# Attention output formed by feature from scaled probabilities, in a new loop order, with the queries' rotated sum on VectorE

## The chip, the cores and the metric

One core of a Trainium2 chip runs the whole program. The metric is the device time of one execution in microseconds, lower is better. The engines are PE (TensorE, the matmuls), DVE (VectorE), ACT (ScalarE), POOL (GpSimd) and SP, which only issues DMAs here. They run side by side, each in its own program order, and wait for each other by semaphores.

## The reference

The input `x` is (4, 1024, 128). A memory stage (a chunked recurrent memory with gates) and its layer norm make a residual `x_mid`; it is the prologue of the kernel and isn't touched. Then six layers follow, of an attention and a feed-forward part, and a last layer norm:

```python
for i in range(6):
    x = attn_layer(shift_tokens(x), Wqkv[i], q_scale[i], k_scale[i], Wo[i]) + x
    x = ffn_layer(shift_tokens(x), ln_g[i], ln_b[i], W1[i], b1[i], W2[i], b2[i]) + x

# attn_layer: 16 heads of 64; windows of 32 tokens look at themselves and the one before
q, k = l2norm(q) * qs, l2norm(k) * ksc
q = q * cos * scale + rotate_half(q) * sin * scale
k = k * cos / scale + rotate_half(k) * sin / scale
sim = where(mask, -big, einsum('bhwie,bhwje->bhwij', q, k) * 8)
out = einsum('bhwij,bhwje->bhwie', softmax(sim), v)     # then out @ Wo
# ffn_layer: layer norm, h @ W1 + b1, a * gelu(gate), @ W2 + b2
```

## The kernel before

`stream()` is one software pipeline over 192 tiles, 6 layers of 32 windows. A tile is 4 batches of 32 tokens, 128 tokens. Each engine has a `body(n)`, written out by hand in the order in which it is to work; the body takes stage after stage of the tiles n down to n-6, a stage of a later age for an earlier tile. `drive` runs it for 6 peeled steps, a loop over pairs of tiles, and 6 peeled steps at the end. So the order on every engine is fixed, and only the semaphores (`wait(engine, name, tile)`) decide when a step starts. `free(...)` waits for those who used a PSUM region before it is written anew.

Activations of 1024 columns (16 heads of 64) lie in three PSUM regions, R0, R2 and R4, and small ones in the banks b6 and b7. A tile goes through these steps, with the lines of the profile:

- POOL copies the input of the tile out of the residual XS into `xt` (L720). PE projects queries, keys and values (L402, four matmuls of 512 columns each in the two passes of float32).
- ACT squares, DVE sums (L633) and multiplies the projection by the rnorm (L643 `normed_q`, `normed_k`, from PSUM).
- POOL rotates: sin part, cos part and their sum for queries (L742, L744, L726) and keys (L724, L728, L737), each on 128 x 1024 in SBUF; L731 scales the tables of the next tile.
- PE transposes `rotated_q` and `rotated_k` (L414), ACT copies them to `queries_t` and `keys_t`; PE adds the mask and makes the scores in R4 (L496, L502).
- DVE takes the maximum and subtracts it into `probs` (L694, L697); ACT exponentiates; DVE sums (L657); PE transposes `probs`, ACT copies them to `probs_t`.
- PE makes the attention output by token (L482) in R0; DVE multiplies it by the inverse of the sum into `attn_out` (L687); PE transposes `attn_out`, ACT copies `attn_out_t`, and PE projects it by `wo` (L431). DVE adds the residual into MS (L665).
- The feed-forward part: center (L516), variance (L533), `normed_mid` (L652), gate and hidden (L464, L527), `activated` (L704), w2 (L455), and the sum into XS (L675, L677), which the next layer reads.

The values go through SBUF to `values_ring`, ordered by key, by 8 DMAs a tile from SP (`values(t, ...)`, L760); between them SP loads the weights of the next layer when their last user has passed.

Of the kernel before, what the change touches and what calls it, by code (L numbers as in the profile page):

```python
# [107 lines left out]
def load_weights(sp, e):  # L108
# [12 lines left out]
    for c, scale in ((0, e["q_scale"]), (2, e["k_scale"])):  # L121
# [8 lines left out]
    sp.dma_start(wo[:, :].rearrange("p (c n) -> p c n", n=DIM),  # L130
                 e["Wo"][0].rearrange("(c p) n -> p c n", p=P)).then_inc(e["wo_in"], 16)
# [157 lines left out]

def stream(nc, e):  # L290
# [12 lines left out]
    with ExitStack() as ctx:  # L303
        def sb(name, shape, dt=F32):
# [27 lines left out]
        attn_out = sb("attn_out", [P, INNER])  # L332
# [10 lines left out]
        names = ("buffers_cleared keys_cleared mask_in mask_issued w1_in x_copied x_ready queries_made keys_made values_made "  # L343
# [4 lines left out]
                 "values_in_sbuf values_by_key transposes_issued attn_issued attn_made attn_normed attn_transposed attn_in_sbuf attn_projected "  # L348
# [47 lines left out]
        def _(pe):  # L396
# [28 lines left out]
            def body(n, par, l=None):  # L425
                if here(n - 4, l):
                    pe.wait_ge(wo_in, loaded(n - 4))
                    free(l, ("activations_made", n - 6))
                    wait(pe, "attn_in_sbuf", n - 4, l)
                    for p in range(PAIRS):  # L430
                        mm = pe.matmul(b6[:, 384:512], wo[:, p * DIM:(p + 1) * DIM], attn_out_t[:, p, :],  # L431
                                       start=(p == 0), stop=(p == PAIRS - 1))
                    mm.then_inc(s["attn_projected"], 1)
                if here(n - 3, l):
                    pe.wait_ge(s["values_by_key"], (n - 2) * (16 * 2 * B))
                if here(n - 2, l) and par == 0:
                    pe.wait_ge(s["keys_cleared"], loaded(n - 2))
                    pe.wait_ge(s["mask_in"], layer(n - 2) * 32 + (window(n - 2) + (NW - 1)) // NW * 16 + 16)
                if here(n - 3, l):
                    free(l, ("values_in_sbuf", n - 1), ("variance_logged", n - 5), ("attn_in_sbuf", n - 4))  # L440
                    wait(pe, "exps_made", n - 3, l)
                    transposes(R2, probs[:, :, :, :].rearrange("p c a k -> p (c a k)"), "probs_transposed")
                if here(n - 2, l):
                    free(l, ("q_normed", n - 1), ("attn_normed", n - 4))
                    wait(pe, "q_rotated", n - 2, l)
                    transposes(R0, rotated_q, "q_transposed")
                if here(n - 6, l):
                    pe.wait_ge(w2_in, loaded(n - 6))
                    wait(pe, "activations_made", n - 6, l)
                    if here(n - 5, l):  # L450
                        wait(pe, "mid_normed", n - 5, l)
                    else:
                        pe.wait_ge(s["x_ready"], n - 7 + NW + 1)
                    for c in range(HC):
                        mm = pe.matmul(b7[:, 384:512], w2[:, c * DIM:(c + 1) * DIM], activated[:, c, :],  # L455
                                       start=(c == 0), stop=(c == HC - 1))
                    mm.then_inc(s["ffn_projected"], 1)
                if here(n - 5, l):
                    pe.wait_ge(s["w1_in"], loaded(n - 5))
                    if not here(n - 6, l):  # L460
                        wait(pe, "mid_normed", n - 5, l)
                    free(l, ("mid_added", n - 4), ("activations_made", n - 6))
                    for c in range(HC):
                        mm = pe.matmul(b6[:, c * P:(c + 1) * P], w1_now[:, (HC + c) * P:(HC + c + 1) * P], normed_mid[:, :],  # L464
                                       start=True, stop=True)
                    mm.then_inc(s["gate_made"], 1)
                if here(n - 2, l):
                    wait(pe, "k_rotated", n - 2, l)
                    free(l, ("probs_in_sbuf", n - 3), ("values_in_sbuf", n - 1))
                    transposes(R2, rotated_k, "k_transposed")  # L470
                if here(n - 3, l):
                    if not here(n - 2, l):
                        wait(pe, "probs_in_sbuf", n - 3, l)
                    free(l, ("q_in_sbuf", n - 2), ("q_normed", n - 1), ("attn_normed", n - 4))
                    pe.sem_inc(s["attn_issued"], 1)
                    for p in range(PAIRS):
                        for a in range(2):
                            q = slice(64 * a, 64 * a + 64)
                            o = a * (INNER // 2) + p * DH
                            for b in range(B):  # L480
                                t = slice(b * WIN, (b + 1) * WIN)
                                mm = pe.matmul(R0[t, o:o + DH], probs_t[q, p, t], values_ring[q, b, p * DH:(p + 1) * DH],  # L482
                                               start=True, stop=True)
                    mm.then_inc(s["attn_made"], 1)
                if here(n - 2, l):
                    mask = mask_now[:, :] if par == 0 else maskb[:, 2 * HS:3 * HS]
                    free(l, ("k_normed", n - 1), ("maxima_subtracted", n - 3))
                    if not here(n - 3, l):
                        wait(pe, "q_in_sbuf", n - 2, l)
                    wait(pe, "k_in_sbuf", n - 2, l)  # L490
# [14 lines left out]
                if here(n - 3, l):  # L505
                    if not here(n - 2, l):
                        wait(pe, "probs_in_sbuf", n - 3, l)
                    wait(pe, "attn_normed", n - 3, l)
                    transposes(R2, attn_out, "attn_transposed")
                if here(n - 4, l):  # L510
                    if l or n - 6 >= 0:
                        pe.wait_ge(s["x_ready"], n - 6 + NW + 1)
                    else:
                        free(l, ("mid_normed", n - 5))
# [3 lines left out]
                if here(n, l):  # L518
                    pe.wait_ge(wqkv_in, loaded(n))
                    wait(pe, "x_copied", n, l)  # L520
                    if not here(n - 3, l):
                        free(l, ("q_in_sbuf", n - 2), ("q_normed", n - 1))
                    project(n, par, 0, R0, "queries_made")
                if here(n - 5, l):
                    wait(pe, "gelu_made", n - 5, l)
# [18 lines left out]
        def _(act):  # L544
# [9 lines left out]
            def body(n, par, l=None):  # L554
                if here(n, l):
                    wait(act, "queries_made", n, l)
                    wait(act, "q_summed", n - 1, l)
                    act.activation(q_squares[:, :], R0[:, :], ACT.Square).then_inc(s["q_squared"], 1)  # L558
                if here(n - 4, l):
                    wait(act, "variance_made", n - 4, l)  # L560
                    act.activation(log_var[:, :], R2[:, 0:P], ACT.Ln, bias=eps[:, 0:1], scale=1.0 / DIM).then_inc(s["variance_logged"], 1)
                    wait(act, "variance_logged", n - 4, l)
                    wait(act, "mid_normed", n - 5, l)
                    act.activation(rstd[:, :], log_var[:, :], ACT.Exp, scale=-0.5).then_inc(s["rstd_ready"], 1)
# [16 lines left out]
                if here(n - 2, l):  # L581
# [1222 lines left out]
```

## Time and profile before

| what | value |
|---|---|
| median of 3 runs | 3440.88 us (3437.19 to 3441.13) |
| profiled execution | 3446.39 us, span 3444.6 us |
| busy: PE, PEld, DVE, ACT, POOL | 3236.4, 2429.2, 2553.1, 2661.5, 2975.1 us |
| instructions | 176715 |

The span is from the first to the last instruction of the profiled execution. PEld is the load of weights into the array, which overlaps the matmuls. A busy share is a mean over the prologue, the loop and the finish, so the loop has to be looked at by itself. The granted clock is TensorE's, 1.00 being the higher of its two levels (2.4 GHz).

### The profile page before, as it was taken

To read this page: it belongs to the slowest core of one execution; us is meant where nothing else is said; L and a number is where in the kernel's file an instruction comes from. 1 tells how busy PE (TensorE), PEld (TensorE's weight loads), DVE (VectorE), ACT (ScalarE), POOL (GpSimd) and SP (SyncE) were. 2 spreads that over 40 slices of the span, in tenths; PEclk is the share of its full clock that TensorE was granted. 3 is DMA by queue.
4 is the path that set the end of the run, shared out by engine and by line. 5 is a ranking of instruction groups with operands and counts; after the bars stand their busy time and mean duration, and the time that the engine had idled before them with its cause. 6 is when DMAs were issued, how large, how long until landed. Compare 5 with 4: busy or idle time off the path is not lost. (4 is left out here: it accounts for less than half of the span.)

```text
span 3444.6 us, 176715 instructions
## 1 busy us (share of the span) xinstructions
PE 3236.4 (94%) x74436; PEld 2429.2 (71%) x74436; DVE 2553.1 (74%) x4323; ACT 2661.5 (77%) x4315; POOL 2975.1 (86%) x1748
## 2 busy tenths in 40 slices
PE   4684899999999999999999999999999999999994
PEld 2463577777777777777777777777777777777773
DVE  6555577777777777777777777777777777777766
ACT  4444578888888888888888888888888888888873
POOL 1335789999999999999999999999999999999981
PEclk9556899999999999999999999999999999999996
DMA  0300111111211111211112111112111112111111
GB/s 28 119 7 25 46 30 32 36 31 37 71 37 30 37 30 46 62 37 30 37 30 62 46 36 31 36 32 73 35 34 33 34 34 55 34 33 35 32 32 55
DMA packets 96151, 137.78 MB, mean 40 GB/s; under 512 B 31840, under 2 KB 41312, under 8 KB 94816
## 3 DMA queue, kind: packets, MB, share of 16 engines
q1 hardware_dynamic: 95520, 136.98, 15.5%
q8 instruction: 37, 0.61, 0.1%
q14 instruction: 18, 0.15, 0.0%
q10 hardware_dynamic: 576, 0.05, 0.0%
HBM read 28.66 MB, written 4.19 MB: 10 GB/s over the span
## 5 line engine op out<-in xcount | busy, mean ns | idle before, releaser
L402 PE MATMUL R<-wqkv,xt 128*128 (+1 forms) x2304 | 1064.8, 599 | 13.2 <-POOL xt L720 13.2
L402 PEld LDWEIGHTS R<-wqkv,xt 128*128 128x128 f32 x2304 | 412.7, 192 | 391.3 <-issue 383.2
L742 POOL TENSOR_TENSOR rotated_q<-normed_q,scaled_tables 128x1024 f32<-128x1024 f32 x192 | 453.8, 2363 | 150.1 <-PE R L414 141.3
L744 POOL TENSOR_TENSOR normed_q<-normed_q,scaled_tables 128x1024 f32<-128x1024 f32 x192 | 455.0, 2370 | 15.1
L728 POOL TENSOR_TENSOR normed_k<-normed_k,scaled_tables 128x1024 f32<-128x1024 f32 x192 | 455.4, 2372 | 0.0
L737 POOL TENSOR_TENSOR rotated_k<-rotated_k,normed_k 128x1024 f32<-128x1024 f32 x192 | 454.2, 2366 | 0.1
L726 POOL TENSOR_TENSOR rotated_q<-rotated_q,normed_q 128x1024 f32<-128x1024 f32 x192 | 452.8, 2358 | 0.0
L724 POOL TENSOR_TENSOR rotated_k<-normed_k,scaled_tables 128x1024 f32<-128x1024 f32 x192 | 452.8, 2358 | 0.0
L431 PEld LDWEIGHTS b<-attn_out_t,wo 128*128 128x128 f32 x3072 | 376.2, 193 | 93.2 <-issue 93.2
L584 ACT ACTIVATE probs_t<-R 128x1024 f32<-128x1024 f32 x192 | 196.5, 1024 | 264.7 <-PE R L414 264.7
L431 PE MATMUL b<-attn_out_t,wo 128*128 128x128 f32 x3072 | 377.6, 277 | 2.1 <-issue 2.1
L694 DVE TENSOR_REDUCE row_max<-R 128x16 f32<-128x1024 f32 x192 | 235.1, 1224 | 160.9 <-PE R L502 154.3
L502 PE MATMUL R<-keys_t,queries_t 64*32 64x64 f32 x24576 | 335.6, 227 | 10.0 <-issue 10.0
L704 DVE SCALAR_TENSOR_TENSOR activated<-b,b1c,gate_gelu 128x128 f32<-128x128 f32 x576 | 166.6, 345 | 237.4 <-PE b L527 237.4
L502 PEld LDWEIGHTS R<-keys_t,queries_t 64*32 64x32 f32 x24576 | 292.4, 105 | 65.6 <-issue 54.9
L482 PE MATMUL R<-values_ring,probs_t 64*32 64x64 f32 x24576 | 286.6, 226 | 5.7 <-issue 5.4
L558 ACT ACTIVATE q_squares<-R 128x1024 f32<-128x1024 f32 x192 | 196.5, 1023 | 117.6 <-PE R L402 117.6
L687 DVE TENSOR_TENSOR attn_out<-R,inv_prob_sum 128x1024 f32<-128x1024 f32 x192 | 235.0, 1224 | 53.1 <-PE R L482 53.0
L482 PEld LDWEIGHTS R<-values_ring,probs_t 64*32 64x32 f32 x24576 | 254.9, 105 | 19.4 <-issue 6.3
L603 ACT ACT_TABLE_LOAD x192 | 246.3, 1283 | 3.4
L596 ACT ACT_TABLE_LOAD x192 | 246.3, 1283 | 3.4
L633 DVE TENSOR_REDUCE q_sums<-q_squares 128x16 f32<-128x1024 f32 x192 | 232.0, 1208 | 20.5 <-ACT q_squares L558 20.5
(272 smaller groups left out, 6773.6 us busy)
## 6 DMA issues: line engine op xcount, KB each, us to landing
values_ring<-values_raw SPq DMA_DIRECT2D x1536, 64.0 KB
wqkv<-in_Wqkv SPq DMA_DIRECT2D x6, 1536.0 KB, 6.8
MS<-in_hidden SPq DMA_DIRECT2D x2, 2048.0 KB, 8.5
wo<-in_Wo SPq DMA_DIRECT2D x6, 512.0 KB, 4.0
keys_t<-in_zeros SPq DMA_DIRECT2D x5, 512.0 KB, 4.2
w<-in_W SPq DMA_DIRECT2D x1, 2304.0 KB, 14.0
tab<-in_rotary SPq DMA_DIRECT2D x1, 2048.0 KB, 16.6
x_mid<-MS SPq DMA_DIRECT2D x8, 256.0 KB, 2.0
```

Of the source, the lines that this page charges most:

```text
L402: mm = pe.matmul(region[:, 512 * h:512 * h + 512], x_tile[:, par, :], wf[:, bass.ds(o, 512)], start=True, stop=True)
L431: mm = pe.matmul(b6[:, 384:512], wo[:, p * DIM:(p + 1) * DIM], attn_out_t[:, p, :], start=(p == 0), stop=(p == PAIRS - 1))
L482: mm = pe.matmul(R0[t, o:o + DH], probs_t[q, p, t], values_ring[q, b, p * DH:(p + 1) * DH], start=True, stop=True)
L502: mm = pe.matmul(R4[t, a * HS + p * K2:a * HS + (p + 1) * K2], queries_t[q, p, t], keys_t[q, :, p, t], start=False, stop=True, skip_group_ ...
L596: act.preload_act_table_set(GELU)
L603: act.preload_act_table_set(LN_EXP)
L724: pool.tensor_tensor(Q4(rotated_k[:, :]), swapped(normed_k[:, :]), table(tp, 3), ALU.mult).then_inc(s["k_sin"], 1)
L726: pool.tensor_tensor(rotated_q[:, :], rotated_q[:, :], normed_q[:, :], ALU.add).then_inc(s["q_rotated"], 1)
L728: pool.tensor_tensor(Q4(normed_k[:, :]), Q4(normed_k[:, :]), table(tp, 2), ALU.mult).then_inc(s["k_cos"], 1)
L737: pool.tensor_tensor(rotated_k[:, :], rotated_k[:, :], normed_k[:, :], ALU.add).then_inc(s["k_rotated"], 1)
L742: pool.tensor_tensor(Q4(rotated_q[:, :]), swapped(normed_q[:, :]), table(par, 1), ALU.mult).then_inc(s["q_sin"], 1)
L744: pool.tensor_tensor(Q4(normed_q[:, :]), Q4(normed_q[:, :]), table(par, 0), ALU.mult).then_inc(s["q_cos"], 1)
```

## The change

The attention output is now formed by feature: the values are the loaded weights and the transposed probabilities move, so that the result stands in R2 with the features on the partitions. It needs no transposes, and ACT copies it to `attn_out_t` as it is. The inverse sums can no longer be applied to it by row; they are applied to `probs` in SBUF before its transposes, in place, by DVE (L696 of the new kernel). Two heads of different parity land in the two partition halves, so the rows of `wo` are loaded in another order, by four DMAs (`wo_parts`). The sum of the rotated queries goes from POOL (L726) to DVE (L661 of the new kernel). All engines' bodies have a new order, with the feed-forward stages one tile later on some engines; `w1_now` is loaded in two halves with a semaphore each.

```diff
-                    for p in range(PAIRS):
-                        for a in range(2):
-                            q = slice(64 * a, 64 * a + 64)
-                            o = a * (INNER // 2) + p * DH
-                            for b in range(B):
-                                t = slice(b * WIN, (b + 1) * WIN)
-                                mm = pe.matmul(R0[t, o:o + DH], probs_t[q, p, t], values_ring[q, b, p * DH:(p + 1) * DH],
-                                               start=True, stop=True)
-                    mm.then_inc(s["attn_made"], 1)
...
-                    transposes(R2, attn_out, "attn_transposed")
...
+                    for j in range(PAIRS // 2):
+                        for b in range(B):
+                            t = slice(b * WIN, (b + 1) * WIN)
+                            o = j * P + b * WIN
+                            for p in (2 * j, 2 * j + 1):
+                                for a in range(2):
+                                    q, h = slice(64 * a, 64 * a + 64), (a + p) % 2
+                                    mm = pe.matmul(R2[64 * h:64 * h + 64, 512 * a + o:512 * a + o + WIN],
+                                                   values_ring[q, b, p * DH:(p + 1) * DH], probs_t[q, p, t], start=True, stop=True)
+                    mm.then_inc(s["attn_made"], 1)
...
+                    wait(act, "attn_made", n - 3, l)
+                    wait(act, "attn_projected", n - 4, l)
+                    act.activation(attn_out_t[:, :, :].rearrange("p c t -> p (c t)"), R2[:, :], ACT.Copy).then_inc(s["attn_in_sbuf"], 1)
...
+                    wait(dve, "q_cos", n - 1, l)
+                    dve.tensor_tensor(rotated_q[:, :], rotated_q[:, :], normed_q[:, :], ALU.add).then_inc(s["q_rotated"], 1)
...
+                    wait(dve, "sums_inverted", n - 2, l)
+                    pr = probs[:, :, :, :].rearrange("p c a k -> p (c a) k")
+                    dve.tensor_tensor(pr, pr, inv_prob_sum[:, :].unsqueeze(2).to_broadcast([P, HEADS, K2]), ALU.mult).then_inc(s["probs_normed"], 1)
...
-                    wait(pool, "q_cos", t, l)
-                    pool.tensor_tensor(rotated_q[:, :], rotated_q[:, :], normed_q[:, :], ALU.add).then_inc(s["q_rotated"], 1)
...
+def wo_parts(e, wo, l):
+
+
+    blocks = wo[:, :].rearrange("p (a j n) -> p a j n", a=2, n=e["DIM"])
+    heads = e["Wo"][l].rearrange("(j q d) n -> q d j n", q=4, d=e["DH"])
+    return [(a, h, blocks[64 * h:64 * h + 64, a, :, :], heads[2 - a if h else 3 * a]) for a in range(2) for h in range(2)]
...
+                    for a, h, rows, of_heads in wo_parts(e, wo, l):
+                        sp.dma_start(rows, of_heads).then_inc(wo_in, 16)
```

POOL in one body of the loop before. `rotated_q<-rotated_q,normed_q` is the sum that moves, and `scaled_tables` are the rotation's tables.

```order
L720 COPY xt<-XS 128x128
L724 TENSOR_TENSOR rotated_k<-normed_k,scaled_tables 128x1024
L726 TENSOR_TENSOR rotated_q<-rotated_q,normed_q 128x1024
L728 TENSOR_TENSOR normed_k<-normed_k,scaled_tables 128x1024
L731 ISA
L731 REGISTER_ALU
L731 TENSOR_TENSOR scaled_tables<-qks,tab 128x256
L737 TENSOR_TENSOR rotated_k<-rotated_k,normed_k 128x1024
L742 TENSOR_TENSOR rotated_q<-normed_q,scaled_tables 128x1024
L744 TENSOR_TENSOR normed_q<-normed_q,scaled_tables 128x1024
```

And now:

```order
L720 COPY xt<-XS 128x128
L723 TENSOR_TENSOR normed_k<-normed_k,scaled_tables 128x1024
L726 TENSOR_TENSOR rotated_q<-normed_q,scaled_tables 128x1024
L728 TENSOR_TENSOR normed_q<-normed_q,scaled_tables 128x1024
L730 TENSOR_TENSOR rotated_k<-rotated_k,normed_k 128x1024
L733 ISA
L733 REGISTER_ALU
L733 TENSOR_TENSOR scaled_tables<-qks,tab 128x256
L741 TENSOR_TENSOR rotated_k<-normed_k,scaled_tables 128x1024
```

POOL has five operations of 1024 columns a tile where it had six, and the queries' two now stand between the keys' cos part and the keys' sum.

DVE in the loop before, from the keys' multiplication on (`R` is a PSUM region, `b` a PSUM bank).

```order
L643 TENSOR_TENSOR normed_k<-R,k_rnorm 128x1024
L683 RECIPROCAL inv_prob_sum<-prob_sum 128x16
L687 TENSOR_TENSOR attn_out<-R,inv_prob_sum 128x1024
L694 TENSOR_REDUCE row_max<-R 128x16
L697 TENSOR_TENSOR probs<-R,row_max 128x2x8x64
L704 ISA
L704 SCALAR_TENSOR_TENSOR activated<-b,b1c,gate_gelu 128x128
```

And now, the two places with the new operations:

```order
L639 TENSOR_REDUCE q_clamped<-q_sums 128x16
L696 TENSOR_TENSOR probs<-probs,inv_prob_sum 128x1024
L644 TENSOR_TENSOR normed_q<-R,q_rnorm 128x1024
...
L657 TENSOR_TENSOR probs<-R,row_max 128x2x8x64
L661 TENSOR_TENSOR rotated_q<-rotated_q,normed_q 128x1024
L665 ISA
L665 TENSOR_TENSOR MS<-b,XS 64x4x32
```

`attn_out` is gone, `normed_q` stands behind the new multiplication of `probs`, and the sum MS behind the new sum of the queries.

PE before, from the transposes of the keys to center:

```order
L414 MATMUL R<-ident,rotated_k 128x64 x16
L482 MATMUL R<-values_ring,probs_t 32x64 x64
L496 MATMUL R<-maskb,spreadb 128x512 x2
L502 MATMUL R<-keys_t,queries_t 32x64 x64
L414 MATMUL R<-ident,attn_out 128x64 x16
L512 REGISTER_ALU
L516 ISA
L516 MATMUL b<-MS,center 128x128
```

And now, from the attention on:

```order
L487 MATMUL R<-probs_t,values_ring 64x32 x64
L491 ISA
L497 MATMUL b<-attn_out_t,wo 128x128 x8
L409 ISA
L409 MATMUL R<-wqkv,xt 128x512
L409 ISA
L409 MATMUL R<-wqkv,xt 128x512
L510 ISA
L510 MATMUL b<-MS,center 128x128
L516 MATMUL b<-activated,w 128x128 x3
L421 MATMUL R<-ident,rotated_k 128x64 x16
L421 MATMUL R<-ident,rotated_q 128x64 x16
```

The attention is followed by the output projection of the tile before it, and both transposes of the rotated tensors now stand behind center and w2.

## Rows read from the trace of the kernel before

**Rows 1.** The page, part 1: busy us of each engine.

```profile
PE 3236.4 (94%) x74436; PEld 2429.2 (71%) x74436; DVE 2553.1 (74%) x4323; ACT 2661.5 (77%) x4315; POOL 2975.1 (86%) x1748
```

**Rows 2.** Busy us by stage: PE, PEld, DVE, ACT, POOL; then clock, DMA share, GB/s.

```profile
480.00:3320.00 2840.00, 2840.00 (x67606) 2151.74 (x67591) 2199.66 (x3457) 2363.43 (x3639) 2717.00 (x1456) 1.00 0.16 39
```

**Rows 3.** The timeline of POOL, copies xt alone: start us, us, engine, line, operation.

```profile
443.46 0.29 POOL L720 COPY xt<-XS 128x128 f32 x1
...
466.13 0.29 POOL L720 COPY xt<-XS 128x128 f32 x1
...
481.73 0.29 POOL L720 COPY xt<-XS 128x128 f32 x1
...
3323.37 0.28 POOL L720 COPY xt<-XS 128x128 f32 x1
```

**Rows 4.** Busy us by stage, the first tiles, columns as in rows 2.

```profile
440.00:460.00 20.00, 16.21 (x330) 11.18 (x328) 10.81 (x16) 11.34 (x19) 13.59 (x8) 0.83 0.12 29
```

**Rows 5.** Groups from 1000 to 3000: busy, mean ns; idle before, its releaser.

```profile
L742 POOL TENSOR_TENSOR rotated_q<-normed_q,scaled_tables 128x1024 f32<-128x1024 f32 x128 | 302.5, 2363 | 76.5 <-PE R L414 76.5
```

**Rows 6.** The timeline in the loop, columns as in rows 3; PEld is the load.

```profile
2003.83 1.21 DVE L643 TENSOR_TENSOR normed_q<-R,q_rnorm 128x1024 f32<-128x1024 f32 x1
...
2004.96 1.21 DVE L633 TENSOR_REDUCE k_sums<-k_squares 128x16 f32<-128x1024 f32 x1
...
2006.09 0.27 DVE L665 TENSOR_TENSOR MS<-b,XS 64x128 f32 x1
...
2006.21 0.66 PE L414 MATMUL R<-ident,rotated_q 64*128 64x64 f32 x16
...
2006.80 0.94 PE L455 MATMUL b<-activated,w 128*128 128x128 f32 x6
2007.02 2.37 POOL L742 TENSOR_TENSOR rotated_q<-normed_q,scaled_tables 128x1024 f32<-128x1024 f32 x1 [0.60 <-PE R L414]
...
2008.34 0.71 PE L414 MATMUL R<-ident,rotated_k 64*128 64x64 f32 x16
...
2008.98 1.49 PE L482 MATMUL R<-values_ring,probs_t 64*32 64x64 f32 x128
...
2009.46 2.37 POOL L744 TENSOR_TENSOR normed_q<-normed_q,scaled_tables 128x1024 f32<-128x1024 f32 x1
...
2012.03 2.36 POOL L724 TENSOR_TENSOR rotated_k<-normed_k,scaled_tables 128x1024 f32<-128x1024 f32 x1
...
2012.39 0.72 PE L414 MATMUL R<-ident,attn_out 64*128 64x64 f32 x16
...
2013.04 0.49 PE L516 MATMUL b<-MS,center 128*128 x2
...
2014.34 2.37 POOL L726 TENSOR_TENSOR rotated_q<-rotated_q,normed_q 128x1024 f32<-128x1024 f32 x1
```

**Rows 7.** The timeline of the prologue: 64x64 loads.

```profile
65.37 3.81 PEld L984 LDWEIGHTS pair<-ident,big 64*64 64x64 f32 x128 [0.81 <-issue]
...
69.10 1.95 PEld L984 LDWEIGHTS bank<-ident,MS 64*64 64x64 f32 x64
```

**Rows 8.** The same: DVE with two SBUF inputs beside L1634 on POOL.

```profile
263.15 2.71 POOL L1634 TENSOR_SCALAR w<-w,lng 128x768 f32<-128x768 f32 x1
263.17 0.70 DVE L1672 SCALAR_TENSOR_TENSOR big<-o_gated_sum,big 128x512 f32<-128x512 f32 x1
```

**Rows 9.** The same a little later, DVE behind POOL.

```profile
278.27 2.20 POOL L1634 TENSOR_SCALAR w<-w,lng 128x768 f32<-128x768 f32 x1
...
278.37 1.34 DVE L1672 SCALAR_TENSOR_TENSOR big<-o_gated_sum,big 128x512 f32<-128x512 f32 x1
```

**Rows 10.** The same beside a copy on POOL.

```profile
121.11 0.45 POOL L1232 COPY staged<-big 128x320 f32 x1
...
121.20 0.40 DVE L1426 SCALAR_TENSOR_TENSOR dz_scratch<-dz,keys_norm 128x32 f32<-128x32 f32 x1 [0.15 <-DVE dz L1422]
...
121.53 0.24 DVE L1426 SCALAR_TENSOR_TENSOR dz_scratch<-dz,keys_norm 128x32 f32<-128x32 f32 x1
```

More of the change, by code:

```diff
@@ L425, in body @@
             def body(n, par, l=None):
[L426 to L429, printed above, removed]
-                    for p in range(PAIRS):
-                        mm = pe.matmul(b6[:, 384:512], wo[:, p * DIM:(p + 1) * DIM], attn_out_t[:, p, :],
-                                       start=(p == 0), stop=(p == PAIRS - 1))
-                    mm.then_inc(s["attn_projected"], 1)
+                if here(n, l):
+                    pe.wait_ge(wqkv_in, loaded(n))
+                    free(l, ("q_in_sbuf", n - 2), ("k_normed", n - 1))
+                    wait(pe, "x_copied", n, l)
+                    project(n, par, 1, R0, "keys_made")
                 if here(n - 3, l):
@@ L438, in body @@
                     pe.wait_ge(s["mask_in"], layer(n - 2) * 32 + (window(n - 2) + (NW - 1)) // NW * 16 + 16)
+                if here(n - 5, l):
+                    pe.wait_ge(s["gate_w_in"], loaded(n - 5))
+                    wait(pe, "mid_normed", n - 5, l)
+                    for c in range(HC):
+                        mm = pe.matmul(b7[:, c * P:(c + 1) * P], w1_now[:, (HC + c) * P:(HC + c + 1) * P], normed_mid[:, :],
+                                       start=True, stop=True)
+                    mm.then_inc(s["gate_made"], 1)
@@ L445, in body @@
[L445 to L464, printed above, removed]
-                                       start=True, stop=True)
-                    mm.then_inc(s["gate_made"], 1)
@@ L517, in body @@
                               start=True, stop=True).then_inc(s["mid_centred"], 1)
[L518 to L523, printed above, removed]
+                if here(n - 6, l):
+                    if not here(n - 4, l):
+                        wait(pe, "activations_made", n - 6, l)
+                    for c in range(HC):
+                        mm = pe.matmul(b6[:, 384:512], w2[:, c * DIM:(c + 1) * DIM], activated[:, c, :],
+                                       start=(c == 0), stop=(c == HC - 1))
+                    mm.then_inc(s["ffn_projected"], 1)
+                if here(n - 1, l):
+                    free(l, ("attn_in_sbuf", n - 3), ("values_in_sbuf", n - 1))
+                    wait(pe, "k_rotated", n - 1, l)
+                    transposes(R2, rotated_k, "k_transposed")
+                    free(l, ("k_normed", n), ("q_in_sbuf", n - 2))
+                    wait(pe, "q_rotated", n - 1, l)
+                    transposes(R0, rotated_q, "q_transposed")
+                if here(n - 4, l):
+                    wait(pe, "mid_squared", n - 4, l)
+                    pe.matmul(b7[:, P:2 * P], ones[:, :], centred_squares[:, :], start=True, stop=True).then_inc(s["variance_made"], 1)
                 if here(n - 5, l):
-                    wait(pe, "gelu_made", n - 5, l)
+                    if l or n - 6 >= 0:
+                        pe.wait_ge(s["x_ready"], n - 6 + NW + 1)
                     for c in range(HC):
@@ L555, in body @@
                 if here(n, l):
[L556 to L564, printed above, removed]
+                    wait(act, "keys_made", n, l)
+                    wait(act, "k_summed", n - 1, l)
+                    act.activation(k_squares[:, :], R0[:, :], ACT.Square).then_inc(s["k_squared"], 1)
+                if here(n - 3, l):
+                    wait(act, "probs_transposed", n - 3, l)
+                    wait(act, "attn_made", n - 4, l)
+                    act.activation(halves(probs_t[:, :, :]), banks(R2[:, :]), ACT.Copy).then_inc(s["probs_in_sbuf"], 1)
+                if here(n - 5, l):
+                    act.preload_act_table_set(GELU)
+                    wait(act, "gate_made", n - 5, l)
+                    wait(act, "activations_made", n - 6, l)
+                    for c in range(HC):
+                        ins = act.activation(gate_gelu[:, c, :], b7[:, c * P:(c + 1) * P], ACT.Gelu,
+                                             bias=b1f[:, bass.ds(layer(n - 5) * (2 * HC) + (HC + c), 1)])
+                    ins.then_inc(s["gelu_made"], 1)
+                    act.preload_act_table_set(LN_EXP)
+                if here(n, l):
+                    rnorm(n, l, k_clamped, "k_sums_clamped", k_log, "k_logged", k_rnorm, "k_normed", "k_rnorm_ready")
                 if here(n - 2, l):
```

240 lines of the change are left out of this document (108 added, 132 removed).

## The prediction, made before the changed kernel had run

> **What bounds the kernel now.** The page says where to look: PE is 94% busy, POOL 86% [rows 1]. Its shares are means over a prologue, a loop over 192 tiles and a finish, so I went to the view by stages. In the loop PE is busy 2840.00 of 2840.00 us at a full granted clock, DVE 2200, ACT 2363, POOL 2717 [rows 2]. The `xt` copies that POOL makes once a tile give the period: from 481.73 to 3323.37 us are 182 tiles, 15.61 us each [rows 3]. The first tiles are slower, 22.7 us from the copy at 443.46 to that at 466.13 [rows 3]; PE has 16.21 busy us of 20 there, and the granted clock is 0.83 [rows 4]. Keep that in mind: this loop with idle time on PE has cost over 20 us a tile, and with none 15.6.
>
> The groups say who waits in between: POOL waits for one thing, 0.60 us a tile (76.5 / 128) for PE's transposes before L742 [rows 5]. So the period is PE's own work, and POOL, with 14.93 us busy (2717 / 2840 of 15.61) and 0.60 of waiting, is only just not the bound. DVE has 12.1 busy and ACT 13.0.
>
> The profiled execution took 3446.4 us, 5.5 above the median of the runs (3440.9); the sum is made against 3446.4, and 5.5 comes off at the end.
>
> **The change, part by part.** *PE.* The transposes of `attn_out` go: they start at 2012.39 and center at 2013.04, 0.65 us [rows 6]. The attention keeps its 64 matmuls, in the profile 128 load and 128 matmul records, 1.49 us now, 1.4 to the next piece [rows 6]. But what is loaded is now 64x64 values with 32 columns moving, where it was 64x32 probabilities with 64 moving. The nearest rows for 64x64 loads are two transposes of the prologue: 128 loads in 3.81 us, and 64 with only two moving columns in 1.95 [rows 7], so 30 ns each either way, set by the load. Those go over two quarters of the array, the new loop over four. If four load beside each other, 128 records take 3.81 / 2 = 1.9 us; if only two do, 3.8. Before, 128 loads in four rows of two halves took 11 ns each (1.4 / 128), which two in flight would hardly give, so I take 1.9, +0.5, and keep 3.8 for the range. PE then has 15.61 − 0.65 + 0.5 = 15.5, or 0.15 less where the new order changes the array's shape less often: 15.3 to 15.6 us a tile, 17.2 to 17.4 with the dear attention.
>
> *POOL.* One sum goes, 2.31 from start to start (L724 at 2012.03 to L726 at 2014.34) [rows 6]: 14.93 − 2.31 = 12.6. *DVE* loses `attn_out` and gains L696 and L661, 1024 columns each; `normed_q` at 2003.83 and the next at 2004.96 are 1.13 apart [rows 6], so 12.1 + 1.13 = 13.2. *ACT* keeps its work and copies `attn_out_t` straight from R2; 13.0 of 15.6 covers its new order. The four `wo` DMAs, the split `w1_now` loads and the SP waits that stand before `values(t0+1)` and `values(t0+3)` come at 5 layer boundaries: 0 where another wait covers them, at most half a tile, 8 us, each; I take 0, and 40 in all for the range.
>
> Without anything further PE would bound at 15.3: (15.3 − 15.61) × 182 = −56 us. But **both new DVE operations read two tiles in SBUF, and the loop had none of that kind**: `normed_q`, `attn_out`, `probs`, MS, XS and `activated` all take one input from PSUM. The prologue shows such an operation beside POOL. L1672 on DVE, 512 columns, takes 0.70 us at 263.17, started within 0.02 of L1634 on POOL, and L1634 then takes 2.71; at 278.37, 0.10 behind L1634, it takes 1.34, and L1634 its usual 2.20 [rows 8, 9]. L1426, 32 columns, takes 0.40 at 121.20, 0.09 behind POOL's copy L1232, and 0.24 at 121.53 [rows 10]. So the first reads and the other waits. POOL doesn't hold for its whole duration: L1672 lost 0.64 from 0.10 after L1634's start, so 768 columns held until 0.74, 0.97 ns each; L1232 held its 320 columns until 0.09 + 0.16 to 0.35 (if DVE's start lies inside its row), at most 1.09 each. A rotation step has two tiles to read: 2 × 1024 × 1.04 (between the two, nearer the dear end) = 2.13 us. Ends: 2 × 1024 × 0.84 = 1.72, if the copy's 0.25 us were half overhead and POOL's rate set it, and 2 × 1024 × 1.09 = 2.24. I take **h = 2.13**.
>
> Beside this stands a rule. "SBUF — State Buffer" of the Trainium skill, section Who interferes with whom, says that whoever issues first gets the shared pair of ports "for the whole instruction". The trace agrees on the order and not on the length: L1634 held 0.74 of its 2.20 [rows 9]. By the rule h would be 2.36, the tile 18.2 us and the time 3917 us.
>
> Where do they meet? The order shows `rotated_q` on DVE behind `q_cos`; at that signal POOL goes on with L730, ahead of DVE's wake, so DVE waits the full h each tile. L696 comes when `k_cos` (L723) starts, by my count of the cycle 0.05 to 0.25 us behind it. Behind L696 stands `normed_q`, for which POOL's L726 waits. Behind the sum stands MS (L665), for which center (L510) on PE waits, and behind center the transposes of `rotated_k`, which free POOL's L741. That closes a loop in which the engines take turns:
> - L741, `xt`, to L723: 2.57, as L744 to L724, 2009.46 to 2012.03
> - L696 waits h, then 1.13; `normed_q` 1.21; POOL wakes 0.15 later, as 2006.21 + 0.66 to 2007.02
> - L726 to L728 2.44, as 2007.02 to 2009.46; to L730 2.31, as 2012.03 to 2014.34
> - the sum waits h, then 1.13; the MS pair, from its first row's 0.27, about 0.6
> - center 0.22 and w2 0.67 (two and six records of 0.11, from 0.94 for six with the last one's end), 0.2 for the change of shape, the transposes of `rotated_k` 0.71 (2008.34); POOL's wake 0.15 [all rows 6].
>
> 2.57 + 1.13 + 1.36 + 4.75 + 1.13 + 0.6 + 1.8 + 0.15 = 13.49, and 2h = 4.26: **17.75 us a tile**. DVE's own row reads 13.2 + 4.26 = 17.5, nearly as much. (17.75 − 15.61) × 182 = +389; 3446.4 + 389 − 5.5 = **3830 us**. With h = 1.72 it is 16.93 and 3681, with 2.24 17.97 and 3870.
>
> **The rivals.**
> - *The likeliest, 38%:* both waits nearly whole, 17.3 to 18.4 us a tile, 3750 to 3950 us.
> - *One whole wait and a short one, 27%:* DVE gets to L696 first, runs its 1.13, and L723 waits that long instead: 17.75 − 2.13 + 0.9 = 16.5; with either end of h, and the dear attention (17.2), 16.3 to 17.3, 3570 to 3750 us. For it: the lead is a tenth of a microsecond, and at 0.02 apart DVE ran free [rows 8].
> - *The clock, 18%:* PE idles 17.75 − 15.4 = 2.3 us a tile, ahead of center and of the transposes of `probs`. In the first tiles it idled too, the granted clock was 0.83, and a tile took 22.7 us [rows 3, 4]. At 19 to 22 us a tile the time is 4060 to 4600. Against it: DVE's and POOL's work doesn't slow with that clock. It decides from where the grant falls in every tile.
> - *The other side, 17%:* the port costs nothing, since the waits fall into time that DVE and POOL have to spare, 15.4 − 13.2 = 2.2 and 2.8 us a tile. It needs the two waits together under 2.2 us, so h of about 1, half of what the 768 columns give for each input; POOL would have to free the port between its reads. Then PE bounds at 15.3 to 15.6, 3385 to 3445 us.
>
> **How the numbers follow.** Of the last 17, 4 are within 0.2% of before (7 us, about what a measurement of this kernel tells from no change) and 13 faster; the rest, 83, is slower. The range goes from the low end of the second case to the middle of the third, 3560 to 4300 us; the likeliest's own is 3750 to 3950.
>
> **What would show it.** Right: L696 and L661 read 2.3 to 3.4 us instead of 1.2, or POOL's rows 1.1 more than 2.36 where DVE was first; PE idles before center, put down to DVE's MS; the `xt` copies are 17 to 18 us apart; the attention's loads take under 2 us. Wrong: DVE's two rows near 1.2 and POOL's near 2.36, so no contention; PE without idle time at 17 us, the dear attention; a granted clock below 0.95 in the loop, the third case; idle time at the layer boundaries alone.

## The result, and the profile after

| | before | changed |
|---|---|---|
| median | 3441.01 us (3437.19 to 3442.42) | 3906.99 us (3904.97 to 3914.93) |
| ratio, 95% interval | | 1.136 (1.134 to 1.138) |
| profiled span, mean clock | 3444.6 us, 0.950 | 3905.1 us, 0.960 |

The change costs 466 us. The prediction was 3830, with 3560 to 4300 as its range. The page's first part answers to [rows 1], and the stretch from 2000 to 3000 us of the loop to [rows 2]; the columns are the same:

```profile
PE 3246.3 (83%) x71364; PEld 2390.1 (61%) x71364; DVE 3465.8 (89%) x4515; ACT 2687.9 (69%) x4315; POOL 2726.9 (70%) x1556
```

```profile
2000.00:3000.00 1000.00, 864.97 (x19583) 641.56 (x19582) 929.58 (x1101) 722.10 (x1101) 749.59 (x386) 1.00 0.14 36
```

PE did nearly the same work (3246 busy us against 3236) but has 13.5% idle time in the loop where it had none; POOL is less busy, and DVE went from 74% to 89%. The granted clock stays at 1.00. The `xt` copies, as [rows 3], first, tenth and last tile:

```profile
316.91 0.29 POOL L720 COPY xt<-XS 128x128 f32<-128x128 f32 x1 [9.49 <-POOLq L744]
...
462.89 0.31 POOL L720 COPY xt<-XS 128x128 f32 x1
...
3770.66 0.31 POOL L720 COPY xt<-XS 128x128 f32 x1
```

The last 182 intervals take 3307.8 us, 18.17 each, against 15.61: +466. The first nine take 146.0 us against 166.0 (here too in the timeline of before, whose first copy is at 315.69), -20, and what comes after the last copy 134.4 against 121.2, +13; the rest is +1. That is the whole 460.5 us between the spans. (The 182 intervals are those between the tenth copy and the last of 192.)

One turn of the loop, as [rows 6]. Read it from L741 on POOL to the next L741:

```profile
2005.54 2.36 POOL L741 TENSOR_TENSOR rotated_k<-normed_k,scaled_tables 128x1024 f32<-128x1024 f32 x1 [2.16 <-PE R L421]
...
2007.85 0.29 POOL L720 COPY xt<-XS 128x128 f32 x1
2008.10 2.35 POOL L723 TENSOR_TENSOR normed_k<-normed_k,scaled_tables 128x1024 f32<-128x1024 f32 x1
...
2008.70 2.83 DVE L696 TENSOR_TENSOR probs<-probs,inv_prob_sum 128x1024 f32<-128x1024 f32 x1
...
2011.45 1.21 DVE L644 TENSOR_TENSOR normed_q<-R,q_rnorm 128x1024 f32<-128x1024 f32 x1
...
2012.81 2.38 POOL L726 TENSOR_TENSOR rotated_q<-normed_q,scaled_tables 128x1024 f32<-128x1024 f32 x1 [2.36 <-DVE normed_q L644]
...
2014.54 2.07 PE L487 MATMUL R<-probs_t,values_ring 64*64 64x32 f32 x128
...
2015.26 2.36 POOL L728 TENSOR_TENSOR normed_q<-normed_q,scaled_tables 128x1024 f32<-128x1024 f32 x1
...
2016.54 2.05 PE L497 MATMUL b<-attn_out_t,wo 128*128 128x128 f32 x16
...
2017.57 2.37 POOL L730 TENSOR_TENSOR rotated_k<-rotated_k,normed_k 128x1024 f32<-128x1024 f32 x1
2017.66 3.37 DVE L661 TENSOR_TENSOR rotated_q<-rotated_q,normed_q 128x1024 f32<-128x1024 f32 x1 [0.39 <-POOL normed_q L728]
...
2019.89 1.72 POOL L733 TENSOR_TENSOR scaled_tables<-qks,tab 128x256 f32 x1
2020.95 0.27 DVE L665 TENSOR_TENSOR MS<-b,XS 64x128 f32 x1
2021.24 0.29 DVE L666 TENSOR_TENSOR MS<-b,XS 64x128 f32 x1
...
2021.72 0.48 PE L510 MATMUL b<-MS,center 128*128 x2 [1.41 <-DVE MS L666]
...
2022.05 0.83 PE L516 MATMUL b<-activated,w 128*128 128x128 f32 x6
...
2022.81 0.71 PE L421 MATMUL R<-ident,rotated_k 64*128 64x64 f32 x16
...
2023.66 2.36 POOL L741 TENSOR_TENSOR rotated_k<-normed_k,scaled_tables 128x1024 f32<-128x1024 f32 x1 [2.05 <-PE R L421]
```

The two DVE rows with two tiles in SBUF, L696 and L661, read 2.83 and 3.37 us; the same work takes 1.22 when nothing is in the way (L661 in e3, L696 in e4, below). L661 starts 0.09 behind POOL's L730 and ends 3.46 us after that start, so DVE was let in 3.46 - 1.22 = 2.24 us after it. L696 starts 0.60 behind L723 and is let in at 2.21; in every other tile it starts 0.71 behind and reads 2.73. And while L661 at last reads, POOL's L733 (256 columns, 0.73 before) is stretched to 1.72. PE's center stands for MS, and POOL's L741 for PE. The groups of the stretch 1000 to 3000, columns as in [rows 5]:

```profile
L661 DVE TENSOR_TENSOR rotated_q<-rotated_q,normed_q 128x1024 f32<-128x1024 f32 x111 | 368.8, 3323 | 46.5 <-POOL normed_q L728 46.5
L696 DVE TENSOR_TENSOR probs<-probs,inv_prob_sum 128x1024 f32<-128x1024 f32 x110 | 305.1, 2774 | 0.0
...
L726 POOL TENSOR_TENSOR rotated_q<-normed_q,scaled_tables 128x1024 f32<-128x1024 f32 x110 | 261.4, 2376 | 259.5 <-DVE normed_q L644 259.5
L741 POOL TENSOR_TENSOR rotated_k<-normed_k,scaled_tables 128x1024 f32<-128x1024 f32 x110 | 260.5, 2368 | 232.6 <-PE R L421 232.6
```

L726 idles 2.36 us a tile for `normed_q` (259.5 / 110), which stands behind L696, and L741 2.11 for PE's transposes (232.6 / 110), which stand behind L661.

### The profile page after: what moved, and what is told of

Its sections match the earlier page's. It is cut to its first block and busy times, and to the rows that moved or that the text cites. A ratio compares the mean times of both kernels' runs of the same rounds, so it can differ in the third digit from the quotient of the medians.

```text
span 3905.1 us, 169921 instructions
## 1 busy us (share of the span) xinstructions
PE 3246.3 (83%) x71364; PEld 2390.1 (61%) x71364; DVE 3465.8 (89%) x4515; ACT 2687.9 (69%) x4315; POOL 2726.9 (70%) x1556
## 5 line engine op out<-in xcount | busy, mean ns | idle before, releaser
L726 POOL TENSOR_TENSOR rotated_q<-normed_q,scaled_tables 128x1024 f32<-128x1024 f32 x192 | 456.1, 2376 | 438.8 <-DVE normed_q L644 438.8
L741 POOL TENSOR_TENSOR rotated_k<-normed_k,scaled_tables 128x1024 f32<-128x1024 f32 x192 | 454.5, 2367 | 410.9 <-PE R L421 402.3
L661 DVE TENSOR_TENSOR rotated_q<-rotated_q,normed_q 128x1024 f32<-128x1024 f32 x192 | 636.9, 3317 | 80.9 <-POOL normed_q L728 80.7
L696 DVE TENSOR_TENSOR probs<-probs,inv_prob_sum 128x1024 f32<-128x1024 f32 x192 | 524.2, 2730 | 0.0
L723 POOL TENSOR_TENSOR normed_k<-normed_k,scaled_tables 128x1024 f32<-128x1024 f32 x192 | 454.0, 2365 | 0.1
L730 POOL TENSOR_TENSOR rotated_k<-rotated_k,normed_k 128x1024 f32<-128x1024 f32 x192 | 452.9, 2359 | 0.0
L487 PE MATMUL R<-probs_t,values_ring 64*64 64x32 f32 x24576 | 400.9, 220 | 12.2 <-issue 11.0
L487 PEld LDWEIGHTS R<-probs_t,values_ring 64*64 64x64 f32 x24576 | 378.8, 135 | 30.7 <-issue 13.3
L585 ACT ACTIVATE centred_squares<-b 128x128 f32<-128x128 f32 x192 | 53.3, 278 | 471.2 <-PE b L510 471.2
L733 POOL TENSOR_TENSOR scaled_tables<-qks,tab 128x256 f32 (+1 forms) x192 | 326.8, 1702 | 0.0
L510 PEld LDWEIGHTS b<-MS,center 128*128 128x128 f32 x384 | 57.8, 188 | 417.7 <-issue 417.7
L510 PE MATMUL b<-MS,center 128*128 (+1 forms) x384 | 93.0, 322 | 264.3 <-DVE MS L666 264.3
L472 PE MATMUL R<-keys_t,queries_t 64*32 64x64 f32 x24576 | 286.3, 226 | 2.2 <-issue 2.2
L634 DVE TENSOR_REDUCE k_sums<-k_squares 128x16 f32<-128x1024 f32 x192 | 231.0, 1203 | 20.6 <-ACT k_squares L558 20.6
## 6 DMA issues: line engine op xcount, KB each, us to landing
tab<-in_rotary SPq DMA_DIRECT2D x1, 2048.0 KB, 16.1
```

The lines of the kernel that those rows point to most:

```text
L472: mm = pe.matmul(R4[t, a * HS + p * K2:a * HS + (p + 1) * K2], queries_t[q, p, t], keys_t[q, :, p, t], start=False, stop=True, skip_group_ ...
L487: mm = pe.matmul(R2[64 * h:64 * h + 64, 512 * a + o:512 * a + o + WIN], values_ring[q, b, p * DH:(p + 1) * DH], probs_t[q, p, t], start=Tr ...
L661: dve.tensor_tensor(rotated_q[:, :], rotated_q[:, :], normed_q[:, :], ALU.add).then_inc(s["q_rotated"], 1)
L696: dve.tensor_tensor(pr, pr, inv_prob_sum[:, :].unsqueeze(2).to_broadcast([P, HEADS, K2]), ALU.mult).then_inc(s["probs_normed"], 1)
L723: pool.tensor_tensor(Q4(normed_k[:, :]), Q4(normed_k[:, :]), table(tp, 2), ALU.mult).then_inc(s["k_cos"], 1)
L726: pool.tensor_tensor(Q4(rotated_q[:, :]), swapped(normed_q[:, :]), table(tp, 1), ALU.mult).then_inc(s["q_sin"], 1)
```

## The experiments

Each was timed beside the kernel before, on the same chip. "Usual tile" is the most frequent distance of two `xt` copies, with two numbers where two distances alternate; "mean tile" is the mean of the last 182, which was 15.61 before and is 18.17 in the changed kernel. All are edits of the changed kernel, but for e8, an edit of the kernel before.

| run | us | ratio to before, 95% interval | usual tile, us | mean tile, us |
|---|---|---|---|---|
| e1 both DVE operations with one SBUF input | 3387.1 | 0.984 (0.982 to 0.985) | 15.19 | 15.36 |
| e2 queries' sum on POOL | 3655.8 | 1.062 (1.060 to 1.064) | 17.5, 16.1 | 16.80 |
| e3 POOL waits for the sum | 3741.2 | 1.088 (1.085 to 1.090) | 17.27 | 17.27 |
| e4 and `normed_q` first | 3607.9 | 1.048 (1.046 to 1.049) | 16.4, 16.5 | 16.51 |
| e5 no pair of SBUF inputs | 3432.7 | 0.998 (0.997 to 0.999) | 15.2, 15.8 | 15.61 |
| e6 inverse sums in PSUM alone | 3636.9 | 1.057 (1.056 to 1.059) | 16.5, 16.8 | 16.70 |
| e7 keys' sum in halves | 3713.3 | 1.079 (1.078 to 1.081) | 17.0, 17.1 | 17.12 |
| e8 before, queries' sum on DVE | 3565.3 | 1.036 (1.035 to 1.038) | 16.2, 16.3 | 16.29 |
| e9 tables ahead of L723 | 3879.3 | 1.128 (1.126 to 1.129) | 17.4, 18.9 | 18.05 |
| e10 e5, tables in POOL's gap | 3422.5 | 0.995 (0.994 to 0.997) | 15.2, 15.6 | 15.53 |

**e1, is it the second SBUF input?**

```diff
-dve.tensor_tensor(rotated_q[:, :], rotated_q[:, :], normed_q[:, :], ALU.add).then_inc(s["q_rotated"], 1)
+dve.tensor_reduce(spare[:, :], heads(rotated_q[:, :]), AX.X, ALU.add).then_inc(s["q_rotated"], 1)
...
-dve.tensor_tensor(pr, pr, inv_prob_sum[:, :].unsqueeze(2).to_broadcast([P, HEADS, K2]), ALU.mult).then_inc(s["probs_normed"], 1)
+dve.tensor_reduce(spare[:, :], pr, AX.X, ALU.add).then_inc(s["probs_normed"], 1)
```

> Leaves out: the two new operations on DVE are replaced by sums over heads that read one tile of 1024 columns in SBUF and write 16 to a spare tile, so the probabilities are not scaled and the cosine part of the queries is not added. Same places, same semaphores, 1.21 us each. Theory (two inputs in SBUF wait for POOL's reads): DVE's rows read 1.2 us, the cycle loses both waits (2.2 us each), PE becomes the bound with no idle time, 15.4 to 15.8 us a tile, 3410 to 3480 us. Rival (the new order or DVE's longer list makes the time, the port doesn't): over 17.5 us a tile, above 3800 us.

It took 3387 us, somewhat less than the 3410 to 3480 expected. Groups and stage of 2000 to 3000:

```profile
L742 POOL TENSOR_TENSOR rotated_k<-normed_k,scaled_tables 128x1024 f32<-128x1024 f32 x65 | 154.0, 2370 | 119.3 <-PE R L422 119.3
...
L662 DVE TENSOR_REDUCE spare<-rotated_q 128x16 f32<-128x1024 f32 x65 | 79.3, 1219 | 10.9 <-POOL normed_q L729 8.9
...
L697 DVE TENSOR_REDUCE spare<-probs 128x16 f32<-128x1024 f32 x65 | 78.6, 1209 | 0.0
```

```profile
2000.00:3000.00 1000.00, 992.18 (x23225) 756.31 (x23210) 872.10 (x1303) 846.97 (x1301) 824.78 (x457) 1.00 0.17 39
```

With operations of the same length in the same places, the new order, the new attention and DVE's longer list are 1.6% faster than before, and PE is the bound again (992 us busy of 1000). So the loss comes with these two operations and not with the order, and the rival falls. By itself e1 doesn't say that it is the second input, since it also writes 16 columns where 1024 were written; e6 below, where the scaling writes its 1024 columns to SBUF and takes 1.22 us, leaves the input. Ten tiles of e1, two a little behind each of the five layer boundaries, take 17.2 to 19.0 us; they make the mean 0.17 longer than the usual tile, 31 us in all. The kernel before and the changed kernel have no such long tiles.

**e2 and e6, one pair at a time.** In e2 the DVE sum goes and POOL gets it back behind `k_rotated`:

```diff
-dve.tensor_tensor(rotated_q[:, :], rotated_q[:, :], normed_q[:, :], ALU.add).then_inc(s["q_rotated"], 1)
+pool.tensor_tensor(rotated_q[:, :], rotated_q[:, :], normed_q[:, :], ALU.add).then_inc(s["q_rotated"], 1)
```

> Only the queries' sum goes back to POOL, behind the keys' sum; everything else as in the changed kernel. Theory: the wait of the sum is gone, the one of the probabilities stays; POOL's own row is then the cycle: L741 2.31, xt 0.25, L723 until DVE has scaled the probabilities 3.35, normed_q and wake 1.36, L726 2.45, L728, keys' sum and queries' sum 2.31 each, tables 0.68: 17.3 us a tile, about 3760 us. Rival (each port wait is paid in full): 18.1 - 2.2 = 15.9 us, 3500 us. Rival (no port): POOL 15.6, 3440 us.

Tiles of 17.5 us are near the 17.3 worked out, but only every other one is; those between took 16.1, since there DVE came first. So the time is 104 us below the 3760 expected, and 156 above the nearer rival. In the timeline:

```profile
2024.53 1.31 DVE L693 TENSOR_TENSOR probs<-probs,inv_prob_sum 128x1024 f32<-128x1024 f32 x1
...
2024.71 1.28 POOL L717 COPY xt<-XS 128x128 f32 x1
```

DVE started 0.18 ahead, took 1.31, and POOL's copy of 128 columns, 0.29 elsewhere, took 1.28. In e6 the sum stays on DVE and the inverse sums move into PSUM (the edit stands at e5).

> The inverse sums in PSUM alone, as in the one before; the queries' sum stays on DVE. Theory: L661 still reads 3.36 us, the scaling 1.2; the cycle of 18.12 us loses L696's 3.35 - 1.13 = 2.22 and is 15.9 us a tile, about 3495 us. Rival (the two waits hide each other, one alone costs as much as both): above 17.5 us, 3790 us.

The scaling took 1.22 and L661's row (L663 in this kernel) still 3.29, but the tile lost 1.5 us and not 2.2 (mean tile 16.70 where 15.9 was expected), and the time is 142 us above what was expected. From L741 to L726 it is now 5.70 us (2008.93 to 2014.63 in its timeline), 7.27 above; by the missing wait alone it would be 5.05. POOL is through with the keys' cos part 0.78 before it can go on, and waits for `normed_q` still: DVE's list from MS on, with a wait for w2 in it, is now the longer way. My cycle left that second way out; the rival falls too.

**e3 and e4, who starts first.**

```diff
 (e3)
+                    wait(pool, "q_rotated", t, l)
                     wait(pool, "k_cos", t, l)
                     pool.tensor_tensor(rotated_k[:, :], rotated_k[:, :], normed_k[:, :], ALU.add).then_inc(s["k_rotated"], 1)
 (e4, besides, on DVE)
+                    normed(n, l, R4, q_rnorm, "q_rnorm_ready", normed_q, "q_rotated", "q_normed")
...
                     dve.tensor_tensor(pr, pr, inv_prob_sum[:, :].unsqueeze(2).to_broadcast([P, HEADS, K2]), ALU.mult).then_inc(s["probs_normed"], 1)
...
-                    normed(n, l, R4, q_rnorm, "q_rnorm_ready", normed_q, "q_rotated", "q_normed")
```

> One wait is added: POOL starts the keys' sum (L730) only when DVE has made the queries' sum. The DVE operation then meets no reading POOL. Theory: L661 takes 1.2 us instead of 3.36; the keys' sum starts about 1.4 us later, so the path from the start of L728 to L741 is 2.36 + 0.1 + 1.22 + 0.15 + 2.36 + 0.06 + 0.71 + 0.15 = 7.1 us instead of 8.4, and the tile 16.8 us; about 3670 us. Rival (POOL is what the loop needs, a wait more on it only costs): 18.5 us or more, above 3950 us.

> As the one before, and on DVE normed_q comes ahead of the scaling of the probabilities. Theory: POOL's L726 is released by normed_q at about the time when L723 ends, and the scaling comes a little ahead of L726's start or just behind it; if ahead, another 1.1 us a tile is saved, 15.7 us a tile, where PE bounds, about 3460 us; if behind, the scaling waits 2.2 us but nothing on POOL waits for it, 15.7 to 16.5 us a tile, up to 3610 us. Rival (order doesn't matter, a port wait lands somewhere else on the path): 16.8 us, 3670 us.

An added wait made the kernel 4% faster, and the sum took 1.23 us. The tile is 0.45 longer than I worked out: `normed_k` waits 1.98 us (114.6 / 58) for the keys' sum, which now comes later, and L741 0.81 for `normed_k`. In e4 the scaling wins by 0.22 us and POOL pays 0.85 (3.23 for 2.38):

```profile
2024.28 1.22 DVE L698 TENSOR_TENSOR probs<-probs,inv_prob_sum 128x1024 f32<-128x1024 f32 x1
...
2024.50 3.23 POOL L726 TENSOR_TENSOR rotated_q<-normed_q,scaled_tables 128x1024 f32<-128x1024 f32 x1 [0.48 <-DVE normed_q L644]
```

So the order came out as in the first case of the expectation, and the time didn't: 3608 us and not 3460. The sum had left out the 0.85, and that POOL stands for DVE in two more places of this turn: L731, the keys' sum, 1.50 us for the queries' sum, and L742 0.81 for `normed_k`. The rival falls, as the swap took 0.76 us off the mean tile of e3.

**e7, how long does POOL hold?**

```diff
-pool.tensor_tensor(rotated_k[:, :], rotated_k[:, :], normed_k[:, :], ALU.add).then_inc(s["k_rotated"], 1)
+pool.tensor_tensor(rotated_k[:, 0:512], rotated_k[:, 0:512], normed_k[:, 0:512], ALU.add)
+pool.tensor_tensor(rotated_k[:, 512:1024], rotated_k[:, 512:1024], normed_k[:, 512:1024], ALU.add).then_inc(s["k_rotated"], 1)
```

> POOL's keys' sum (L730) is made in two halves of 512 columns, nothing else changes. Theory (DVE waits for the reads of the operation that has begun, about 2.2 ns a column, and then goes first): L661 reads 1.2 + 1.1 = 2.3 us instead of 3.36, the second half is stretched by 1.0, the tile is 1.1 us shorter, 17.0 us, about 3700 us. Rival (DVE waits until POOL is through with both, or has spare time): L661 stays above 3.2 us and the time within 1% of 3907 us.

The timeline of POOL and DVE:

```profile
2014.87 1.27 POOL L730 TENSOR_TENSOR rotated_k<-rotated_k,normed_k 128x512 f32<-128x512 f32 x1
2014.95 2.27 DVE L661 TENSOR_TENSOR rotated_q<-rotated_q,normed_q 128x1024 f32<-128x1024 f32 x1 [0.48 <-POOL normed_q L728]
...
2016.10 2.24 POOL L731 TENSOR_TENSOR rotated_k<-rotated_k,normed_k 128x512 f32<-128x512 f32 x1
```

As the theory said, to a tenth: DVE's 2.27 end 2.35 after L730's start, so it was let in at 1.13, against 2.24 for 1024 columns, 1.1 ns for a column of an input; the second half was stretched by 0.97.

**e9, a start moved by half a microsecond.** `scaled_tables` is made between `xt` and `k_cos`.

> The changed kernel with POOL's scaling of the tables (L733, 256 columns) moved from behind the keys' sum to between xt and L723. Both new operations stay on DVE. Theory (who starts first reads, the other waits): L723 then starts about 0.1 us behind L696 instead of 0.6 ahead of it, so L696 takes 1.2 to 1.5 us, L723 is stretched by about 1.0, L726 comes 0.7 us earlier in the cycle: 17.5 us a tile, about 3790 us. L661 stays at 3.36. Rival (DVE always gives way, whoever starts first): L696 keeps 2.7 us or more and the cycle gets 0.7 longer, 18.8 us, about 4030 us.

Both outcomes came, in neighbouring tiles:

```profile
2048.76 2.35 POOL L729 TENSOR_TENSOR normed_k<-normed_k,scaled_tables 128x1024 f32<-128x1024 f32 x1
2048.79 3.40 DVE L696 TENSOR_TENSOR probs<-probs,inv_prob_sum 128x1024 f32<-128x1024 f32 x1
...
2067.58 1.22 DVE L696 TENSOR_TENSOR probs<-probs,inv_prob_sum 128x1024 f32<-128x1024 f32 x1
2067.65 3.36 POOL L729 TENSOR_TENSOR normed_k<-normed_k,scaled_tables 128x1024 f32<-128x1024 f32 x1
```

POOL 0.03 us ahead: DVE waits 2.18. DVE 0.07 ahead: POOL waits 1.0. Tiles with DVE first mostly take 17.4 us, near the 17.5 worked out, those with POOL first 18.9, and the mean, 18.05, gains nearly nothing. Of two operations the one that starts first reads, and here hundredths of a microsecond separate the starts. In part the clock takes it back: its mean grant from 2000 to 3000 us is 0.97 here and 1.00 in the changed kernel. The grant fell to the lower level (1.2 GHz) for a moment in 57 of the last 182 tiles, and tiles with DVE first took 18.1 us on average where it did and 17.45 where it didn't.

**e8, the sum alone, in the old order.**

```diff
+                    wait(dve, "q_cos", n - 1, l)
+                    dve.tensor_tensor(rotated_q[:, :], rotated_q[:, :], normed_q[:, :], ALU.add).then_inc(s["q_rotated"], 1)
                     summed(n, l, q_squares, "q_squared", q_sums, "q_summed")
...
-                    pool.tensor_tensor(rotated_q[:, :], rotated_q[:, :], normed_q[:, :], ALU.add).then_inc(s["q_rotated"], 1)
```

> The kernel before, in its own order, with one edit: the queries' sum goes to DVE, ahead of q_sums. Theory (a port wait costs where something stands behind it): the sum comes when POOL's L728 is nearly through its reads, waits 0 to 1 us, and nothing but DVE's slack of 3.5 us a tile pays; PE still bounds, 15.6 us a tile, 3425 to 3480 us. Rival (two inputs on DVE cost a full wait on the path wherever they stand): 15.6 + 2.2 = 17.8 us, about 3840 us.

Neither. Groups from 2000 to 3000:

```profile
L738 POOL TENSOR_TENSOR rotated_k<-rotated_k,normed_k 128x1024 f32<-128x1024 f32 x62 | 207.6, 3348 | 0.0
L743 POOL TENSOR_TENSOR rotated_q<-normed_q,scaled_tables 128x1024 f32<-128x1024 f32 x62 | 146.4, 2361 | 154.8 <-PE R L414 154.8
...
L649 DVE TENSOR_TENSOR rotated_q<-rotated_q,normed_q 128x1024 f32<-128x1024 f32 x62 | 89.7, 1447 | 0.0
```

DVE's row reads 1.45, a wait of 0.2 for the small L732, but then POOL's L738 is stretched by 1.0 to 3.35, and POOL stands 2.5 us (154.8 / 62) for PE's transposes. I had counted what DVE waits and not what it makes POOL wait. How the 0.7 us a tile divide between the stretched keys' sum and the later queries' sum stays open.

**e5 and e10, the whole computation without such a pair.** The queries' sum as in e2, the reciprocal also moved behind `normed_mid`, and (lines shortened):

```diff
-dve.reciprocal(inv_prob_sum[:, :], prob_sum[:, :])...
+dve.reciprocal(b7[:, 384:384 + HEADS], prob_sum[:, :])...
...
-dve.tensor_tensor(pr, pr, inv_prob_sum[:, :].unsqueeze(2)...
+dve.tensor_tensor(pr, pr, b7[:, 384:384 + HEADS].unsqueeze(2)...
...
 pe.wait_ge(s["gate_w_in"], loaded(n - 5))
+wait(pe, "probs_normed", n - 3, l)
```

> The whole computation, without a DVE operation on two tiles in SBUF: the queries' sum goes back to POOL behind the keys' sum, and the inverse sums lie in free columns of PSUM bank b7 (the reciprocal then comes behind normed_mid, and PE's gate waits for probs_normed), so that the scaling reads one tile in SBUF and one in PSUM. Theory: the scaling takes 1.2 us, POOL has 14.9 busy us and 0.2 to 0.5 of waits, PE 15.3: 15.3 to 15.6 us a tile, 3385 to 3445 us. Rival (POOL with six operations becomes the bound behind the longer waits of this order): above 16 us a tile, 3510 us or more.

> As e5 (whole computation, no DVE operation on two tiles in SBUF), with POOL's scaling of the tables between the keys' cos part and the queries' sin part, where POOL waited up to 0.65 us for normed_q in every other tile. Theory: the wait is filled, POOL's six operations and the rest make 15.1 us, PE 15.2: 15.2 to 15.4 us a tile, 3385 to 3415 us. Rival (the wait moves to L742, which then stands for PE's transposes of rotated_k): as e5, 3433 us, within 0.3%.

e5 is 0.2% below the kernel before, e10 0.5%. For e5 that isn't the loop: its mean tile is 15.61 as before, and the 11 us between the two spans lie in a start 2 us earlier and first nine tiles 20 us shorter, against an end 11 us longer. e10's loop gains 15 us. Its 3422.5 us lie between the 3385 to 3415 that I expected and the rival's 3433, and the wait has moved as in the rival: in half of its tiles POOL stands for PE's transposes ahead of its first operation, L741 of the changed kernel (23.4 us in 32 waits from 2000 to 3000). POOL with six operations is busy 96% of e10's loop. e1, where it makes five but part of the computation is left out, is 1% faster; that POOL's sixth operation is what separates the two wasn't tried.

## Why the prediction came out right, and 77 us low

**The bound, and what the change does to PE.** Right. The attention takes 2.00 us (2014.54 to 2016.54) where 1.9 was taken for four loads beside each other, and the dear attention, 3.8, falls. Without the port e1 gives 3387; the sum for that case was -56 us, thus 3385. That they agree is partly luck: e1's loop gave 46 us and not 56, with a usual tile shorter than the 15.3 forecast and 31 us at the layer boundaries, which the sum had put at 0, and the rest came from first tiles 27 us shorter against an end 12 us longer.

**The two reads.** Right in kind: both rows far above 1.2, POOL's rows at 2.36, L741 and center waiting as said, copies 18.1 apart. My h was 2.13; it measured 2.24 for L661 and 2.21 for L696, at the top of the bounds. The 1.04 ns a column was a middle of two prologue rows, and the dear one (1.09) was right for this kind of operation. The rule of "SBUF — State Buffer" in the Trainium skill, section Who interferes with whom, was put at 3917 us (its h of 2.36 in the sum makes 18.21 us a tile and 3914). The trace comes near to it for POOL operations with two inputs, which hold nearly the whole, 2.24 of 2.36, while L1634, with one, held 0.74 of 2.20 [rows 9]. But that its time is closer to 3907 than mine is luck: its h is 0.12 to 0.15 too long, twice, and this makes up for the MS pair, which is too short. With the measured 2.24 the sum gives 3870.

**Where they meet.** L661 as said. L696 stood 0.60 to 0.71 behind L723, not 0.05 to 0.25; so its row shows less than a full wait (2.83), while the loop pays nearly the same, from L723 to `normed_q` 3.35 us where the sum had 3.26.

**The loop's sum.** By its terms: 2.56, 3.35, 1.36, 4.76, then from L730 to MS 3.38 (3.26 in the sum), MS to center 0.77 (0.6), center to L741 1.94 (1.95). Together 18.12 against 17.75. The failing terms are h, +0.2, and the MS pair with PE's wake, +0.17, which I had set at 0.6 from one row. 182 × 0.42 (18.17 - 17.75) is the 77 us; the turn shown is 18.12 and the next kind 18.22. The rest cancels by luck: outside these 182 intervals the span grew by -20 + 13 + 1 = -6 us, and the 5.5 us that the sum took off, because the profiled execution of before was that much above the median, were not there after (3906.91 against 3906.99).

**The rivals.** *DVE first at L696* is real, as e2, e4 and e9 show, but in the changed kernel POOL leads by 0.6 to 0.7; L696 reads under 2.5 us in seven of 192 tiles only, all near the start or the end. *The clock*: PE idles 2.4 us a tile and the grant is 1.00; the first tiles, which I took as a warning, got shorter, with a grant of 1.00 from 440 to 460 us where it had been 0.83. The third case didn't come about, but it wasn't far-fetched: in e9, a small edit away, the grant is 0.97. What keeps it up in one and not in the other stays open. *The other side*, a free port, is refuted by e7, where the wait follows the columns.

## What to carry to other kernels

Before an elementwise operation moves to VectorE, count its inputs in SBUF and look at what GpSimd reads at that moment; a row of the profile with 1.2 us says nothing about it if one input was in PSUM then. Price both sides, what VectorE waits for GpSimd's operation and what that operation's successor waits for VectorE, and follow both around the loop. An operand of 16 columns put into PSUM took the whole wait of its operation away (L696, 2.73 to 2.83 us in the changed kernel, 1.22 in e6), though the loop gave back only part of it; an order that lets one engine come just before the other turns over by hundredths of a microsecond.

## What the runs showed of the hardware that I had not expected

- The start alone decides, down to 0.03 us: POOL ahead by 0.03, DVE waits 2.18; DVE ahead by 0.07, POOL waits 1.0 (e9).
- The victim may be small: a copy of 128 columns took 1.28 us instead of 0.29 (e2), the scaling of 256 columns 1.72 instead of 0.73. The cost is what the other holds, about 1.0 for 1024 columns of DVE and, for POOL's operations with two inputs, 1.1 ns a column and input (L730 and e7), not a share of one's own work.
- A small second input counts as a whole one: the inverse sums are 16 columns, read again for each head, and in SBUF they cost the full wait; in PSUM nothing (L696 at 2.73 to 2.83 us against 1.22 in e5 and e6).
- A GpSimd operation shows its normal 2.36 us while it blocks; only the victim's row is longer (L730 2.37 beside L661 3.37).
